# Filler matmuls ahead of known waits of TensorE, and feed-forward 1's first layer in chunks with its low parts on two engines

## The edit

Twelve of the early score parts (the third to the fourteenth), and each XT, get filler matmuls ahead of a wait: the identity against 512 columns of a weight in float32, written to a bank that the next real matmul overwrites, and read by nobody. An XT of sequences 0 to 2 of self-attention has one, each later XT two. H1 becomes four parts of one chunk: one before the last OT, two before the last AT, one before the last Y; its wait for the last turned attention is dropped. In all four sequences GpSimd makes the low parts of chunks 0 and 2, and VectorE those of 1 and 3.

```diff
@@ -158,8 +158,12 @@
 
     out = []
     for kind, i, n in parts:
+        if (kind, i) == ("OT", G_ALL - 1):
+            out += [("H1", 0, 0)]
+        if (kind, i) == ("AT", 2 * B - 1):
+            out += [("H1", 0, 1), ("H1", 0, 2)]
         if (kind, i) == ("Y", 2 * B - 1):
-            out += [("H1", 0, 0)]
+            out += [("H1", 0, 3)]
         out.append((kind, i, n))
         if (kind, i) == ("RS", 2 * B - 1):
             out += [("H2", 0, 0), ("H2", 0, 1)]
@@ -438,7 +442,7 @@
         gate_done, up_done = sem("gate_done"), sem("up_done")
         gelu_done, f_done = sem("gelu_done"), sem("f_done")
         h_mm, h_act = sem("h_mm"), sem("h_act")
-        h1_full, h1_low = sem("h1_full"), sem("h1_low")
+        h1_full, h1_low, h1_low_dve = sem("h1_full"), sem("h1_low"), sem("h1_low_dve")
         hff_high, hff_low, wff_split = sem("hff_high"), sem("hff_low"), sem("wff_split")
         stored = sem("stored")
         y_done = sem("y_done")
@@ -751,8 +755,10 @@
             pool.wait_ge(hff_high, b + 1)
             nc.gpsimd.tensor_tensor(h_ff[:, 1, :], hT[:, b, :], h_ff[:, 0, :].bitcast(F32), ALU.subtract).then_inc(hff_low, 1)
 
-        def pool_ff_low(pool, b):
-            for c in range(NF):
+        def pool_ff_low(pool, b, chunks=range(NF)):
+            for c in chunks:
+                if c % 2:
+                    continue
                 pool.wait_ge(h1_full, NF * b + c + 1)
                 nc.gpsimd.tensor_tensor(h1_parts[1][:, c, :], h1_whole[:, c % 2, :], h1_parts[0][:, c, :].bitcast(F32),
                                         ALU.subtract).then_inc(h1_low, 1)
@@ -780,7 +786,7 @@
             if kind == "HX":
                 pool_ff_input(pool, 0)
             if kind == "H1":
-                pool_ff_low(pool, 0)
+                pool_ff_low(pool, 0, [n])
             if kind == "QL":
                 pool_split(pool, q_whole, q_high, q_dense[2], q_dense[1], q_dense[0], q_low, i)
             if kind == "KL":
@@ -1001,6 +1007,11 @@
             if kind == "XT":
                 pe.wait_ge(hT_ready, trn(4 + i // B) + i % B + 1)
 
+        def pe_filler(dst, count):
+
+            for _ in range(count):
+                nc.tensor.matmul(dst, ident[:, :], wo_sb[:, 0:4, :].rearrange("p c d -> p (c d)"), start=True, stop=True)
+
         def pe_narrow(pe, kind, i, n):
             own = i < G_SELF
             a, g, b = i // NG % 2, i % NG, i // NG % B
@@ -1033,6 +1044,8 @@
                 if no <= 2:
                     pe.wait_ge(x_upd, upd(3) + B)
                     pe.wait_ge(hT_ready, trn(3) + B)
+                if 2 < no <= 14:
+                    pe_filler(out_bank[:, :], 1)
                 wait(pe, top_ready, no - 2)
                 for u in range(2):
                     if own:
@@ -1105,11 +1118,12 @@
                                             start=True, stop=True)
                 last.then_inc(misc_full, 1)
             if kind == "H1":
-                pe_h1(pe, 0)
+                pe_h1(pe, 0, [n])
             if kind == "H2":
                 pe_h2(pe, 0, [n])
             if kind == "XT":
                 ring_fill(pe, kind, i)
+                pe_filler(ring_of(kind, i)[:, :], 1 if i < B - 1 else 2)
                 pe.wait_ge(xn_ready, nrm(4 + i // B) + i % B + 1)
                 for q in range(QT):
                     last = nc.tensor.transpose(ring_of(kind, i)[:, q * P:(q + 1) * P], xn[:, i % B, q, :], ident[:, :])
@@ -1247,14 +1261,13 @@
         H_COUNT = {key: NF * (n + 1) for n, key in enumerate(H_ORDER)}
         h_banks = score_bank
 
-        def pe_h1(pe, b):
+        def pe_h1(pe, b, chunks=range(NF)):
             if b == 0:
                 pe.wait_ge(ff_loaded, 32 + 48)
                 pe.wait_ge(top_ready, len(NO["S"]))
-                pe.wait_ge(attn_turned, 2 * B)
             pe.wait_ge(hff_low, b + 1)
             pe.wait_ge(wff_split, 10)
-            for c in range(NF):
+            for c in chunks:
                 n = H_COUNT[(1, b)] - NF + c
                 wait(pe, h_act, n - 3)
                 for m, (mw, mh) in enumerate(((0, 0), (0, 1), (1, 0))):
@@ -1263,7 +1276,8 @@
                 last.then_inc(h_mm, 1)
 
         def pe_h2(pe, b, chunks=range(NF)):
-            pe.wait_ge(h1_low, NF * (b + 1))
+            pe.wait_ge(h1_low, NF // 2 * (b + 1))
+            pe.wait_ge(h1_low_dve, NF // 2 * (b + 1))
             for c in chunks:
                 n = H_COUNT[(2, b)] - NF + c
                 wait(pe, h_act, n - 3)
@@ -1384,8 +1398,7 @@
             if kind == "HX":
                 act_ff_high(act, n)
             if kind == "H1":
-                for c in range(NF):
-                    act_relu(act, 1, 0, c)
+                act_relu(act, 1, 0, n)
             if kind == "H2":
                 act_relu(act, 2, 0, n)
             if kind == "HT":
@@ -1568,7 +1581,7 @@
                 nc.vector.tensor_tensor(dst, turned[:, :, :, 0:DH1], bcast(inverse.rearrange("p t (h w) -> p t h w", w=1), [P, QT, NG, DH1]),
                                         ALU.mult).then_inc(attn_done, 1)
             if kind == "H1":
-                dve_ff_whole(dve, 0)
+                dve_ff_whole(dve, 0, [n])
             k, b = 4 + i // B, i % B
             if kind == "U":
                 dve.wait_ge(misc_full, MISC_FULL["Y", i])
@@ -1582,15 +1595,19 @@
             if kind == "NM":
                 dve_norm_of(dve, k, b, (0, 1) if n == 0 else (2, 3))
 
-        def dve_ff_whole(dve, b):
-
-            for c in range(NF):
+        def dve_ff_whole(dve, b, chunks=range(NF)):
+
+            for c in chunks:
                 n = H_COUNT[(1, b)] - NF + c
                 dve.wait_ge(h_act, n + 1)
-                wait(dve, h1_low, NF * b + c - 1)
+                wait(dve, h1_low_dve if c % 2 else h1_low, NF // 2 * b + c // 2)
                 col = C_B1 + c
                 nc.vector.tensor_scalar(h1_whole[:, c % 2, :], h_banks[n % 4][:, :], cols[:, col:col + 1], 0.0,
                                         ALU.add, ALU.max).then_inc(h1_full, 1)
+                if c % 2:
+                    dve.wait_ge(h1_full, NF * b + c + 1)
+                    nc.vector.tensor_tensor(h1_parts[1][:, c, :], h1_whole[:, 1, :], h1_parts[0][:, c, :].bitcast(F32),
+                                            ALU.subtract).then_inc(h1_low_dve, 1)
 
         def dve_update(dve, k, b):
```

## The program it belongs to

```python
def _L1_xattn_ref(x, y, ...):                      # x (4, 512, 128), y (4, 77, 96), FF_DIM = 512
    q, k, v = jnp.split(x @ w_qkv + b_qkv, 3, axis=-1)
    sa = mha(q, k, v) @ w_so + b_so                # self-attention, 16 heads of 8, 512 keys
    x = layer_norm(x + sa, ln_g, ln_b)
    ca = mha(x @ w_q + b_q, y @ w_k + b_k, y @ w_v + b_v) @ w_co + b_co   # cross-attention, 77 keys
    x = layer_norm(x + ca, ln_g, ln_b)
    h = jax.nn.relu(x @ w1 + b1)                   # feed-forward 1, first layer
    h = jax.nn.relu(h @ w2 + b2)                   # second layer, 512 x 512
    return layer_norm(x + h @ w3 + b3, ln_g, ln_b)
```

## The kernel as it stood

| what | before |
|---|---|
| median of 3 runs | 1173.73 us |
| lowest, highest | 1169.5, 1183.13 us |
| profiled execution's own time | 1176.86 us |
| span of the profile | 1175.1 us |
| mean granted TensorE clock | 0.957 |
| busy PE / DVE / ACT / POOL | 92% / 65% / 58% / 42% |
| chain that ended last, PE / DVE / issue | 76% / 8% / 5% |

### One profiled run, no edit

The page is one execution under the profiler, slowest core; times in us unless marked ns, Lnnn a source line. Parts: engine busy times, 40 slices in busy tenths (PEclk is TensorE's granted clock), DMA queues, the critical chain, the costliest instruction groups (busy, mean ns, idle before and its releaser), DMA issues.

```text
span 1175.1 us, 18697 instructions
## 1 busy us (share of the span) xinstructions
PE 1084.2 (92%) x6458; PEld 683.8 (58%) x6458; DVE 767.1 (65%) x1317; ACT 677.2 (58%) x1452; POOL 490.6 (42%) x439
## 2 busy tenths in 40 slices
PE   2699999999999999999999989889999999898896
PEld 1466666667666666777667657523434333454775
DVE  4487777777777777256665644488988872675233
ACT  2477777777777777234443442257776765566230
POOL 4276666676665566134433231211011020336444
PEclk9899999999999999989999989979998977899898
DMA  4321111121111121100100000451221021220000
GB/s 127 61 50 38 37 37 37 38 53 37 37 37 37 37 52 28 39 1 2 46 1 2 1 1 1 105 143 31 61 64 28 10 41 45 54 45 2 1 9 27
DMA packets 34283, 44.04 MB, mean 37 GB/s; under 512 B 10287, under 2 KB 16751, under 8 KB 34192
## 3 DMA queue, kind: packets, MB, share of 16 engines
q1 hardware_dynamic: 33184, 39.33, 14.1%
q0 software_dynamic: 1008, 3.53, 1.0%
HBM read 18.40 MB, written 7.66 MB: 22 GB/s over the span
## 4 chain that ended last, share of the span: by engine, by line
PE 76%; DVE 8%; issue 5%; ACT 4%; POOL 3%; SPq 2%; DMA 2%; POOLq 0%; DVEq 0%; ACTq 0%
PE out_bank L910 10%; PE pt_bank L899 9%; PE score_pair L892 9%; PE out_bank L1085 6%; PE score_pair L1140 6%; PE pt_bank L1064 3%; PE score_pair L1272 3%; PE proj_bank L929 2%; PE score_pair L939 2%; DVE nmax L1553 2%; PE out_bank L956 2%; PE proj_bank L879 2%; PE score_pair L1041 2%; PE proj_bank L868 2%; PE pt_bank L946 2%
## 5 line engine op out<-in xcount | busy, mean ns | idle before, releaser
L733 POOL TENSOR_TENSOR arena<-arena,rden 128x1024 f32<-128x1024 f32 x128 | 240.7, 1894 | 168.6 <-DVE rden L1488 168.6
L1553 DVE TENSOR_REDUCE nmax<-score_pair 128x2 f32<-128x1024 f32 (+1 forms) x160 | 179.1, 1135 | 43.1 <-PE score_pair L1045 20.9
L1302 ACT ACTIVATE arena<-score_pair,nmax 128x512 f32<-128x512 f32 x256 | 175.1, 697 | 1.5 <-DVE nmax L1484 0.8
L892 PE MATMUL score_pair<-k_turn,split 128*128 128x512 f32 x512 | 161.4, 427 | 15.1 <-DMA k_turn<-split 13.0
L1484 DVE TENSOR_REDUCE nmax<-score_pair 128x2 f32<-128x1024 f32 x128 | 153.1, 1217 | 15.4 <-PE score_pair L892 14.3
L899 PEld LDWEIGHTS pt_bank<-ident,arena 128*128 128x128 f32 x1024 | 117.7, 141 | 64.7 <-issue 47.3
L1375 ACT ACTIVATE arena<-pt_bank 128x512 f32<-128x512 f32 (+1 forms) x214 | 122.4, 596 | 55.6 <-PE pt_bank L1064 22.1
L899 PE MATMUL pt_bank<-ident,arena 128*128 128x128 f32 x1024 | 146.9, 276 | 1.0 <-ACT pt_sb L1306 0.7
L1491 DVE COPY pt_sb<-pt_bank 128x512 f32<-128x512 f32 x128 | 88.5, 692 | 83.2 <-PE pt_bank L899 83.0
L910 PE MATMUL out_bank<-pt_sb,v_sb 128*64 128x512 f32 x512 | 124.0, 605 | 0.0
L892 PEld LDWEIGHTS score_pair<-k_turn,split 128*128 128x128 f32 x512 | 86.2, 193 | 28.6 <-issue 15.0
(11 more groups left out here) (229 smaller groups left out, 1971.3 us busy)
## 6 DMA issues: line engine op xcount, KB each, us to landing
k_turn<-split SPq DMA_DIRECT2D x128, 128.0 KB, 2.3
split<-rows_q SPq DMA_DIRECT2D x96, 64.0 KB
rows_q<-dense SPq DMA_DIRECT2D x16, 256.0 KB, 2.0
k_turn<-rows_k SPq DMA_DIRECT2D x48, 64.0 KB
rows_k<-dense SPq DMA_DIRECT2D x8, 256.0 KB, 2.7
x<-in_x SPq DMA_DIRECT2D x4, 256.0 KB, 3.6
wo_sb<-in_L_xattn_wo POOLq DMA_DIRECT2D x2, 512.0 KB, 5.6
arena<-in_L_xattn_w POOLq DMA_DIRECT2D x1, 1024.0 KB, 6.3
```

The source lines that it names most:

```text
L733: nc.gpsimd.tensor_tensor(pair, pair, bcast(inverse, [P, 2, S]), ALU.mult).then_inc(deep_probs, 1)
L892: last = nc.tensor.matmul(score_bank[n % 4], q_pair[h][:, a, q * P:(q + 1) * P], kk[:, a, :], start=m == 0, stop=m == 1)
L1302: nc.scalar.activation(probs_deep[:, a, n, :], score_bank[n % 4], ACT.Exp, bias=nmax[:, a, n:n + 1], accum_out=den[:, a, n:n + 1]).then_in ...
L1553: nc.vector.reduce_max(dst, src, AX.X, negate=True).then_inc(top_ready, 1)
```

## Measured

Run time went down by 1.1%.

| what | before | changed |
|---|---|---|
| median of 4 runs | 1171.62 us | 1152.52 us |
| lowest, highest | 1163.07, 1183.13 us | 1150.51, 1157.77 us |
| ratio, 95% interval | | 0.9889 [0.9840, 0.9937] |
| span of the profile | 1175.1 us | 1148.7 us |
| mean granted clock in it | 0.957 | 0.992 |

The medians stand 1.6% apart and the ratio says 1.1%, because the ratio leaves out runs more than 1.5% above the fastest of their kernel, and the profiled execution of the kernel before is one of these. Run again on another chip in 12 runs, the changed kernel took 1161.09 us against 1170.65 us of 23 runs, ratio 0.9937 [0.9898, 0.9976]; the means of these runs, none left out, are 1160.1 and 1173.4 us. The gain is thus about 1%, not as large as the first four runs suggest.

A forecast was written before the change was run, and what follows sets the result against it. The prediction took TensorE to bound the narrow-head phases, losing most to its clock. Its terms summed as 1173.7 - 18 - 5 + 7 = 1157.7 us, forecast as 1157 us, with a range of 1145 to 1171.

The forecast's parts named there:

- the outcome that had the smaller chance, within 1%: Whole kernel: time within 1% of the kernel before, chance 0.28, against 0.66 for faster by over 1%.
- 18 less 7: Fillers: about 18 us of clock loss regained late in self-attention, less about 7 us of filler work added at XT.
- The sum: Whole kernel: 18 us off for the clock, 5 off for feed-forward 1, 7 added for fillers at XT.
- Clock late in self-attention, 18 of 22.8 us given back by the fillers at XT: Windows from 880 to 1020 us lose 22.8 us to the clock; fillers preventing three of four falls regain about 18.
- Fillers at the score parts, 0 us: Twelve fillers at the score parts, where VectorE's maxima pace the loop: clock gained and filler spent about cancel, 0 us.
- Fillers at XT, 7 us of cost: Thirteen fillers at XT are 13.8 us; waits hide 6 or 7, and about 7 us is added to TensorE.
- Low parts and H1, 5 us: Feed-forward 1: of TensorE's 6.5 us wait for GpSimd's low parts, earlier H1 and two engines give back 5 us.
- The other side, 1181 us: Clock falls anyway; fillers cost 7 us at XT and 5 at the score parts, against 5 gained: about 1181 us.

## Afterwards

### Why the prediction was right

The kernel got faster, and 1152.5 us lies in the range of 1145 to 1171; the 12 later runs, at 1161.1 us, do too, though their ratio of 0.9937 belongs to the outcome that had the smaller chance, within 1%. The main cause is that the fillers keep TensorE at full clock, at a price that takes back over half of it. The mean granted clock was 0.932 to 0.975 in 31 runs of the kernel before and 0.979 to 0.989 in ten runs with the fillers alone, whose mean time was 1164.6 us against 1175.2. With feed-forward 1's change alone the clock stayed at 0.942 to 0.974, and with both it was 0.979 to 0.992.

From the clock and the time of 108 runs of the kernels with and without each part, by a least-squares fit, comes this estimate: 0.01 of clock is worth 9.6 us; at an equal clock the twelve fillers at the score parts cost 9.0 us, the thirteen at XT 8.1, and feed-forward 1's change takes 4.1 off. The fillers alone raised the mean clock by 0.029, which is 28 us, for 17 us of work: 11 us are left, and 10.6 were measured. That is close to the forecast for the fillers, 18 less 7, or 11 us, but in part by luck: most of the net gain was at the score parts, which had been put at 0, and little of it at XT (below). The fillers help where the clock falls and not elsewhere: against the runs of the kernel before in which its clock held best they gain nothing (ratio 1.0002 [0.9957, 1.0046]), while the slowest run went from 1200.75 (of 31) to 1170.19 us (of 10). Feed-forward 1's change alone has the ratio 0.9934 [0.9879, 0.9988]. The two ratios multiply to 0.9936, and the whole change had 0.9937. The medians do not add up in this way: 10.2 us for the fillers alone, 12.1 for the feed-forward alone, 9.6 for both on the other chip. The sum forecast 16 us; the medians moved by 19.1 us in the first measurement and by 9.6 in the second.

The stretches named below are cut on TensorE: from the first score part to the transposes of the first layer norm (XT0), on to those of the fourth (XT3), which ends self-attention, through cross-attention to the second layer of feed-forward 1, and to the end.

- **Clock late in self-attention, 18 of 22.8 us given back by the fillers at XT.** That fillers keep the clock up was right. That the idle time alone brings the falls was not: with the fillers moved behind the waits the idle times were back, and the clock was 0.978 to 0.990 in ten runs. And the gain was sized too large, from one execution. XT0 to XT3 went from 159.1 to 144.7 us, 14.4, and taking the XT fillers out again brought 159.1 back. But without any fillers one profile took 146.4 us, the clock having fallen for only 3.4 us at a time, by luck. Over all runs the XT fillers raised the mean clock by 0.008 and 0.011 (without and with those at the score parts), which by the estimate is 8 to 11 us and not 18, and for 8 us of work. The mean time went up by 0.1 us with them in the first case [-8.5, 8.6] and down by 2.9 in the second, a change of -2.9 [-8.6, 2.0]; the -11 us that 18 less 7 make lies outside both. So this step missed in size.
- **Fillers at the score parts, 0 us.** This is the other step that missed. In the pair of profiles it looks right, 93.4 to 92.9 us. It was sized from one execution of the kernel before, in which the clock was at half for only 17 us there. Without these fillers two other profiles had half clock for 47.8 and 78.5 us from the first score part on, and took 103.2 and 115.3 us; with them in place ahead of the wait the stretch took 92.8 to 97.3 us in four profiles. From one profile to another the difference is thus between 3.9 us lost and 22.5 gained. Over all runs they raised the mean clock by 0.014 and 0.017 (without and with those at XT), by the estimate 14 to 16 us for 9 us of work, which leaves a gain of 5 to 7 us; part of the profiles' difference comes from an idle time ahead of the first filler, which they do not touch. The kernel without them alone took 1166.8 us, against 1161.1 with them on the other chip. I had also reasoned that VectorE paces this stretch and hides a slow TensorE. TensorE does wait for VectorE's maxima in the kernel before, 7.5 us in ten times, but where the clock stays low there is nothing to hide behind: in the kernel without these fillers VectorE is busy for 23.4 of 40 us from 800 us on and TensorE for 39.3.
- **Fillers at XT, 7 us of cost.** The size was right (8.1 us by the estimate over all runs, 6 in the profiles) and the place was not. In self-attention they are hidden: XT0 to the next XT took 51.1 us before and 51.1 after. In cross-attention they cost almost all of their work: XT3 to the second layer took 70.3 us without and 74.9 to 75.0 with the six that stand there, and the two ahead of the last XT, which had no wait, another 1.5 us (82.4 to 83.9 us from the second layer to the end). A filler took 0.86 us at full clock, half of the 1.72 us that two hold in the chain of waits, and not the 1.06 us that I took from a Y.
- **Low parts and H1, 5 us.** About right: 4.1 us at an equal clock by the estimate over all runs. From the kernel with fillers only to the whole change, XT3 to the second layer went from 78.4 to 74.9 us and the stretch behind it from 87.1 to 83.9, of which a short stretch at half clock in the former is, as an estimate, 1.5 us: 3.5 + 1.7 = 5.2 us. A second profile of the whole change has the same 83.9 us but 80.1 us ahead of it, with two falls of 3.4 us and a wait of 1.9 us for a DMA.
- **The other side, 1181 us.** It needed long falls in spite of the fillers. In the four profiles with all 25 of them half clock came to 0, 10.2, 13.6 and, with the fillers moved behind the waits, 17.0 us in all, and none of the 36 runs with all fillers had a mean clock under 0.978.
- **Not in the sum.** The 6.0 us that the changed kernel's profile is ahead at the first score part are no part of the change. The start of that part lay between 752.2 and 758.4 us in eight profiles, with and without it.

How the second gain looks in the chain of waits. The kernel before, sequence 0, four low parts one after the other on GpSimd and then the second layer, whose 24 matmuls start at half clock:

```profile
1083.74 4.96 POOL k_turn L757 x4
1088.75 8.23 PE score_pair L1272 x24
```

The changed kernel, where only the last of GpSimd's two is on the chain, and the filler ahead of the last XT behind it:

```profile
1062.90 1.27 POOL k_turn L763
1064.17 0.64 issue
1064.81 5.73 PE score_pair L1286 x24
1070.55 1.72 PE pt_bank L1013 x4
```

### What to carry to other kernels

Where TensorE is the bound and its clock changes from run to run, one profile shows one draw: read what a loss costs from several executions, set the time of each run against its clock, and judge a remedy by the mean, the spread and the slowest runs as well as by the ratio. Count a filler at its full price (25 fillers of 0.86 us are 21.5 us of work, and at an equal clock 17 us of it, by the estimate above, were added to the time), and put it where half clock is seen in several executions. The eight fillers behind XT3 cost 6 us; a kernel without these alone was not tried. Splitting a chain of elementwise steps between two engines is a small gain, about 4 us here, but it does not hang on the clock.

### What the runs showed of the hardware

- The granted clock had two levels, 1.0 (2.4 GHz) and 0.5 (1.2 GHz). The Trainium skill, in "TensorE: Matmul & The Clock Gate", Part 1, says that half rate is the default and that activity releases the full one; the two levels agree with the rows here.
- I had not expected that a busy TensorE can stay at half clock for so long. In the kernel without fillers at the score parts it was busy for 39.30 of 40 us from 800 to 840 us, with the score, transposed and PV matmuls of self-attention, at a mean clock of 0.59, and only after 78.5 us did the clock rise for good. With one float32 filler per score part, the clock was back after 10.2 us in two profiles (one of them with the filler behind the wait) and did not fall there in three; in these three TensorE had also been idle for only 0.4 to 1.3 us ahead of the first score part, against 2.7 and 4.8 us in the two with the long stretches. Which property of the fillers does this (their rows, their type or the idle time that they fill) was not tried.
- A fall can follow an idle time as short as 1.06 us, at the second XT (10.2 us at half clock in the kernel before), and the same idle time passed without one in the kernel with feed-forward 1's change alone. At the third XT, after 1.5 us of idle time, half clock lasted 24 us in the one and 3.4 in the other. Idle time is not the whole cause: with the fillers behind the waits the idle times were there, and the mean clock was 0.978 to 0.990 in ten runs, against 0.979 to 0.992 in twelve with the fillers ahead.
- The Trainium skill, in "Perfetto Trace Analysis", Matmul Optimizations, advises that "it's important that matmuls execute back-to-back in batches"; the kernel before is a case of it, with a mean clock of 0.932 to 0.975 and 1155.7 to 1200.8 us in 31 runs of the same code.
